# Two transformer stacks whose head turns one sequence before the first products, and the other three behind them

**Profiler page.** How to read it: one execution, slowest core, us unless ns; L and a number is a source line. 1 busy time by engine, 2 the same in 40 slices (tenths; PEclk the granted TensorE clock), 3 DMA queues, 4 the chain that set the end, 5 groups by cost and what they waited for, 6 DMA issues and landing times. The chain is left out here.

```text
span 3572.4 us, 155462 instructions
## 1 busy us (share of the span) xinstructions
PE 3361.6 (94%) x61986; PEld 2513.6 (70%) x61986; DVE 3340.5 (94%) x11899; ACT 2246.3 (63%) x4043; POOL 2705.4 (76%) x2440
## 2 busy tenths in 40 slices
PE   7799999999999999988699679999999999999997
PEld 4677777777777777763466467777777777777775
DVE  7899999999999999965799799999999999999995
ACT  2466777777676767654422156676767676777774
POOL 1698888888888888843244288888888888888882
PEclk9899999999999999998799699999999999999999
DMA  1122222222322222220000112222232222232222
GB/s 45 51 73 66 59 73 63 73 63 64 75 62 62 71 64 54 56 53 17 1 1 1 36 38 73 63 62 72 58 76 64 61 71 67 57 75 59 57 54 55
DMA packets 133393, 200.34 MB, mean 56 GB/s; under 512 B 36544, under 2 KB 67264, under 8 KB 132544
## 3 DMA queue, kind: packets, MB, share of 16 engines
q1 hardware_dynamic: 132672, 190.39, 21.7%
HBM read 38.21 MB, written 1.05 MB: 11 GB/s over the span
## 5 line engine op out<-in xcount | busy, mean ns | idle before, releaser
L621 PE MATMUL stack_work<-stack_w_qkv,stack_xst 128*128 128x256 f32 (+2 forms) x3858 | 1170.4, 433 | 19.9 <-ACT stack_sq L900 15.7
L1370 POOL TENSOR_TENSOR stack_roped<-stack_rot_c,stack_rot_s 128x512 f32<-128x512 f32 x768 | 979.4, 1287 | 225.1 <-PE stack_work L631 115.2
L1380 POOL TENSOR_TENSOR stack_roped<-stack_roped,stack_rnorm 128x512 f32<-128x512 f32 x768 | 790.8, 1043 | 159.3 <-DVE stack_rnorm L1147 159.3
L621 PEld LDWEIGHTS stack_work<-stack_w_qkv,stack_xst 128*128 128x128 f32 x3858 | 666.5, 195 | 182.6 <-issue 102.0
L900 ACT ACTIVATE stack_sq<-stack_work 128x512 f32<-128x512 f32 x768 | 458.1, 597 | 517.8 <-DVE stack_rot_s L1115 509.9
L1113 DVE TENSOR_TENSOR stack_rot_c<-stack_work,rot_tables 128x512 f32<-128x512 f32 x768 | 517.1, 673 | 22.3 <-PE stack_work L621 19.4
L1115 DVE TENSOR_TENSOR stack_rot_s<-stack_work,rot_tables 128x512 f32<-128x512 f32 x768 | 520.4, 678 | 0.0
L1124 DVE TENSOR_REDUCE stack_ssq<-stack_sq 128x8 f32<-128x512 f32 x768 | 513.0, 673 | 3.3
L1158 DVE CUSTOM_DVE_ANT_0 stack_s_m<-stack_bank_s,band 128x64 f32<-128x64 f32 x3072 | 469.3, 217 | 9.0 <-PE stack_bank_s L646 5.8
L631 PE MATMUL stack_work<-ident,stack_roped 128*128 128x128 f32 x3072 | 436.0, 278 | 17.4 <-ACT stack_sq L900 9.3
L631 PEld LDWEIGHTS stack_work<-ident,stack_roped 128*128 128x128 f32 x3072 | 353.3, 141 | 116.0 <-issue 78.8
(11 more groups left out here) (256 smaller groups left out, 5381.6 us busy)
## 6 DMA issues: line engine op xcount, KB each, us to landing
stack_p_pairs<-stack_p_turned SPq DMA_DIRECT2D x1536, 64.0 KB
stack_v_even<-stack_v_nat SPq DMA_DIRECT2D x384, 128.0 KB, 2.3
stack_w_qkv<-table_ffn_qkv SPq DMA_DIRECT2D x192, 96.0 KB
stack_w_o<-table_ffn_wo SPq DMA_DIRECT2D x12, 512.0 KB, 3.9
stack_w<-table_ffn_w SPq DMA_DIRECT2D x12, 384.0 KB, 3.3
stack_w<-table_ffn_w SPq DMA_DIRECT2D x12, 192.0 KB, 3.1
x_outer<-L_attn_a_X SPq DMA_DIRECT2D x4, 256.0 KB, 8.0
ret_xpos<-table_xpos SPq DMA_DIRECT2D x1, 1024.0 KB, 7.4
```

The costliest lines, as they stand in the source:

```text
L621: last = pe.matmul(bank[:, s], xst[:, g.row, P * T:P * (T + 1)], w_qkv[:, g.half, col:col + 512 // pieces], start=True, stop=True)
L1370: pool.tensor_tensor(roped[:, i, T % 2, :], rot_c[:, i % 2, :], rot_s[:, i % 2, :], ALU.add).then_inc(done["roped_" + c], 1)
L1380: pool.tensor_tensor(r, r, rnorm[:, T % 2, i, :].unsqueeze(2).broadcast_to([P, 8, HD]), ALU.mult).then_inc(done["united_" + c], 1)
```

**Old kernel.**

- time, median of 3 (lowest to highest): 3582.15 us (3579.5 to 3582.72)
- profiled execution: its own time, its span: 3574.18 us, 3572.4 us
- busy PE, DVE, POOL, ACT: 94%, 94%, 76%, 63%
- mean granted clock of TensorE: 0.971
- first stack: statistics begin, first product begins: 92.65 us, 106.28 us
- second stack: statistics begin, first product begins: 2037.77 us, 2051.40 us

**Task.**

```python
x = L0_attn_a_X
x = x + _L0_attn_a_ref(_layernorm(x), W_Q, W_K, W_V)
x = x + _L0_ffn_ref(_layernorm(x), ...)          # stack, first run
x = x + _L0_attn_b_ref(_layernorm(x), ...)
x = x + _L0_ffn_ref(_layernorm(x), ...)          # stack, second run

def _L0_ffn_ref(x, ...):
    for i in range(DEPTH):                       # DEPTH = 6
        # 16 heads of 64, windows of 32, q and k normalised and rotated
        x = attn_layer(shift_tokens(x), Wqkv[i], q_scale[i], k_scale[i], Wo[i]) + x
        x = ffn_layer(shift_tokens(x), ln_g[i], ln_b[i], W1[i], b1[i], W2[i], b2[i]) + x
    return x
```

**Modification.** Sequence 0 alone is transposed and copied before the slots begin. Sequences 1 to 3 are transposed by PE within slot 4, between q1 of tile 0 and q0 of tile 1, into banks of the scores and the output, and copied by ACT within slot 4 behind the squares of tile 0. PE waits for all four sequences, and for the constants, at the start of slot 5. Two memsets on which sequence 0 depends come first on DVE under a semaphore of their own; the one of `v_nat` moves from DVE to POOL. The statistics are taken for tiles 0 to 3, then 4 to 15. The first layer's weights are loaded in six pieces of 256 KB instead of 16 of 96 KB, the four of q and k first under their own semaphore, for which alone the first products wait.

```diff
-N_CONSTS = 8
+N_CONSTS = 6
...
+        def qkv_loaded(layer):
+
+            return 16 * (2 + 16 * (DEPTH - 1)) * run + 16 * (2 + 16 * layer)
...
-            for piece in range(16):
-                load_qkv(0, piece)
+            for c in CHUNKS:
+                columns = slice(512 * PARTS[c], 512 * (PARTS[c] + 1))
+                sp.dma_start(w_qkv[:, 0, columns], w["qkv"][0, :, columns]).then_inc(qk_first, 16)
+            for c in ("v1", "v0"):
+                columns = slice(512 * PARTS[c], 512 * (PARTS[c] + 1))
+                sp.dma_start(w_qkv[:, 0, columns], w["qkv"][0, :, columns]).then_inc(qkv_in, 16)
...
-                    pe.wait_ge(qkv_in, (g.layer + (layer0 + 1)) * 256)
+                    if g.layer == 0:
+                        pe.wait_ge(qk_first, 64 * (run + 1))
+                    else:
+                        pe.wait_ge(qkv_in, qkv_loaded(g.layer))
...
-                    last = pe.transpose(work[s][:, P * n:P * (n + 1)],
+                    last = pe.transpose((early[s] if s else work[0])[:, P * n:P * (n + 1)],
                                         natural(s)[:, P * n:P * (n + 1)], ident[:, :])
...
                     project(*at(4), "q1")
+                    if is_slot(N, 4):
+                        for s in range(1, BATCH):
+                            turn_in(s)
...
                 elif T == 1:
+                    if is_slot(N, 5):
+                        pe.wait_ge(consts_set, N_CONSTS * (run + 1))
+                        wait_x(pe, -1)
                     wait(pe, "mid_set", N - 11)
                     project(*at(4), "k0")
...
-            pe.wait_ge(consts_set, N_CONSTS * (run + 1))
-            for s in range(BATCH):
-                turn_in(s)
-            wait_x(pe, -1)
+            pe.wait_ge(x_zeroed, 2 * (run + 1))
+            turn_in(0)
             slots(pe, slot)
...
                     square(*at(4), "q1")
+                    if is_slot(N, 4):
+                        act.wait_ge(consts_set, N_CONSTS * (run + 1))
+                        for s in range(1, BATCH):
+                            enter(s)
                     exponent(*at(6), 1)
                     keep(*at(5), "q0")
                     guess(*at(4))
...
-            act.wait_ge(consts_set, N_CONSTS * (run + 1))
             act.preload_act_table_set(TABLE)
-            for s in range(BATCH):
-                enter(s)
+            enter(0)
             slots(act, slot)
...
-            for n in range(16):
-                dve.bn_stats(stats[:, n, :], xo[:, n, :]).then_inc(x_stats, 1)
-            dve.wait_ge(x_stats, 32 * run + 16)
-            for n in range(16):
-                dve.bn_aggr(meanvar[:, n, :], stats[:, n, :]).then_inc(x_stats, 1)
-            dve.memset(xst[64:P, :, 0:1], 0.0).then_inc(consts_set, 1)
-            dve.memset(mshift[64:P, :, 0:1], 0.0).then_inc(consts_set, 1)
-            dve.memset(v_nat[96:P, 3, :, :, :], 0.0).then_inc(consts_set, 1)
+            dve.memset(xst[64:P, :, 0:1], 0.0).then_inc(x_zeroed, 1)
+            dve.memset(mshift[64:P, :, 0:1], 0.0).then_inc(x_zeroed, 1)
+            for first, last in ((0, 4), (4, 16)):
+                for n in range(first, last):
+                    dve.bn_stats(stats[:, n, :], xo[:, n, :]).then_inc(x_stats, 1)
+                dve.wait_ge(x_stats, 32 * run + first + last)
+                for n in range(first, last):
+                    dve.bn_aggr(meanvar[:, n, :], stats[:, n, :]).then_inc(x_stats, 1)
             normed(0, 4)
             normed(4, 16)
-            wait_x(dve, -1)
             slots(dve, slot)
...
             inverse_std(1, 0, 4)
             inverse_std(2, 4, 16)
+            pool.wait_ge(x_rstd, 2 * run + 2)
+            pool.memset(v_nat[96:P, 3, :, :, :], 0.0).then_inc(consts_set, 1)
+            pool.wait_ge(consts_set, N_CONSTS * (run + 1))
             slots(pool, slot)
```

More of the change, by code:

```diff
@@ L416, in ffn_stack @@
         consts_set, x_var, x_stats, x_rstd = (entry[n] for n in ("consts_set", "x_var", "x_stats", "x_rstd"))
+        x_zeroed, qk_first = entry["x_zeroed"], loads["qk_first"]
         xn_nat, x_turned, x_back, pe_back, x_added = (entry[n] for n in (
@@ L571, in layer_loads @@
                         if n == 0:
-                            sp.wait_ge(qkv_in, 256 * layer + 256 * (layer0 + 1))
+                            sp.wait_ge(qk_first, 64 * (run + 1))
+                            sp.wait_ge(qkv_in, qkv_loaded(layer))
                             apart(sp, layer)
@@ L1013, in enter @@
                 act.wait_ge(x_turned, BATCH * run + s + 1)
-                act.copy(xst[0:64, s, 0:SEQ], work[s][0:64, :])
-                act.copy(xst[64:P, s, 1:SEQ + 1], work[s][64:P, :]).then_inc(done["x_set"], 1)
+                bank = early[s] if s else work[0]
+                act.copy(xst[0:64, s, 0:SEQ], bank[0:64, :])
+                act.copy(xst[64:P, s, 1:SEQ + 1], bank[64:P, :]).then_inc(done["x_set"], 1)
             def slot(N, T, G, at, of):
@@ L1399, in inverse_std @@
             def inverse_std(n, first, last):
-                pool.wait_ge(x_stats, 32 * run + 16 + last)
+                pool.wait_ge(x_stats, 32 * run + 2 * last)
                 cols = slice(first, last)
@@ L2498, in program @@
             "consts_set", "x_var", "x_stats", "x_rstd", "xn_nat", "x_turned", "x_back", "pe_back", "x_added")}
+        shared["entry"]["x_zeroed"] = ctx.enter_context(nc.semaphore("ffn_x_zeroed"))
+        shared["loads"]["qk_first"] = ctx.enter_context(nc.semaphore("ffn_in_qk_first"))
         shared["passed"] = ctx.enter_context(nc.semaphore("ffn_passed"))
```

**Predicted.** DVE was taken as the limit behind the stack heads (3.93 of 4 us busy); 5.4 us gained less 1.6 to 2.0 lost nets 3.4 to 3.8 us per stack, about 7 in all: 3575 us, range 3570.5 to 3579.5.

**Outcome.** The kernel needs nearly the same time, 0.2% less.

| | before | after |
|---|---|---|
| time, median of 16 runs each (lowest to highest) | 3578.78 us (3570.12 to 3586.37) | 3570.16 us (3565.93 to 3579.52) |
| ratio after to before, 95% interval | | 0.998 [0.9972, 0.9989] |
| profiled execution: its own time, its span | 3574.18 us, 3572.4 us | 3569.66 us, 3567.9 us |
| mean granted clock of TensorE | 0.971 | 0.971 |
| first stack: head starts, first product begins | 92.61 us, 106.28 us | 92.58 us, 100.84 us |

The kernel became faster by 0.2%, with an interval of 0.11% to 0.28%. The ratio times the 3582.15 us known at the prediction is 3575.0 us; the median of 3570.16 us belongs with the 3578.78 us that the kernel before took in the same runs.

A forecast was written before the change was run, and what follows sets the result against it.

The forecast's parts named there:

- The first product earlier by 5.4 us per stack: At each stack head: new copy order saves 4.3 us, v_nat memset moved to POOL about 1.1 us, together 5.4 us.
- That this gain passes whole into the fill: Behind the heads DVE is the limit, so whatever the fill gains or loses should reach the end almost unchanged.
- The weights are no limit: At the head: 1 MB at 212 GB/s takes 4.9 us, landing near 99.5 to 100 us, before a product at 100.9.
- The rival: At the heads: four 256 KB transfers complete only at about 106 us, first product as before, 3586 us; slower 0.04.
- 1.6 to 2.0 us given back per stack by the copies between tile 0 and tile 1: Six copies end near 120.2 us, then k0 of tile 1 takes 1.85 us; DVE reads it at 122.1, not 120.55.
- The sum: Over both stacks: net 3.4 to 3.8 us gained per stack, about 7 us in all, giving 3575 us.
- The clock can move it by 1 us or two: In the fill: clock grants can move the forecast gain by 1 us or two.

**Why the prediction was right, and which terms were not.**

Instants here are counted from the head's start, the first instruction of a stack. The fill is the stretch behind it in which the pipeline's stages come into use one by one. A rotation is DVE's multiplication of one product, a half of a tile's q or k, with the cosine table; the first four belong to tile 0 (k0, q0, k1, q1), the next four to tile 1 (q0, k0, k1, q1).

**The main cause.** The 0.2% come from the order at the two stack heads: the first products no longer wait for the copies of three sequences that they don't read. With all four sequences transposed and copied ahead of the first product again and everything else as changed, the kernel took 3578.27 us, a ratio of 1.0003 [0.9989, 1.0017] to the kernel before, against 0.998 [0.9972, 0.9989] for the change; with the order alone changed it took 0.9986 [0.9974, 0.9998]. In the traces the whole change is 2.6 us ahead in each stack at the eighth rotation (30.43 and 30.32 us instead of 33.02 and 32.95), 5.2 us together. The lead is 2.0 and 2.1 us at the 33rd rotation, 4.4 and 1.9 us at the last of each stack, and the two profiled executions differ by 4.5 us in all (3572.4 and 3567.9 us). The ratio says 7.2 us of 3578.78, with an interval of 3.9 to 10.0 that holds all of these.

**The first product earlier by 5.4 us per stack: right.** It came at 8.26 us instead of 13.67. Of it, 4.3 us were to come from the copies and 1.1 us from the memset taken off DVE; the first normalisation did come about 1.2 us earlier (97.21 us instead of 98.40).

**That this gain passes whole into the fill: wrong by 0.5 us.** The step was the equation of "first product" with "start of the fill". DVE still normalised tiles 4 to 15 when the product was there, and that took 3.68 us instead of 3.17, because the memset now ran on POOL at the same time. So the first rotation gained 4.9 us (10.99 instead of 15.85 us). Two of DVE's twelve operations took 1.05 and 0.86 us, all others about 0.34 us; with the memset back on DVE none took over 0.35 us. The Trainium skill, "SBUF — State Buffer", section "SBUF: two separate sides", says that DVE in a 2-port mode and GpSimd take one shared port pair as an exclusive lock for a whole instruction. By that rule, the two long operations end just behind the memset, and they do, at 101.03 and 101.10 us where the memset ended at 100.95. The section also says that the one that starts first keeps the pair; the trace has DVE's operation start first, by 0.02 us (99.97 and 100.00 us), and yet it was the one held up, so that part of the rule doesn't come out of these rows.

**The weights are no limit: right, for a reason other than the rate used.** The product followed the copy by 0.10 us. The rival, that the four large transfers land only at the end of the whole burst and the kernel becomes slower, did not happen. With the 16 small pieces put back, of which all must have landed, the first product came 1.1 us later, and DVE's first rotation 0.4 us later; whether by the size of the pieces or by the wait for all of them was not told apart. The prediction priced the large transfers at the 212 GB/s of the small ones. That rate is about the pace at which the small ones were issued, as the DMA queue's rows show, of the kernel before and of the changed one:

```profile
92.62 7.60 SPq L504 DMA_DIRECT2D stack_w_qkv<-table_ffn_qkv  x16
```

```profile
92.59 1.75 SPq L589 DMA_DIRECT2D stack_w_qkv<-table_ffn_qkv  x4
```

Sixteen issues in 7.60 us are 207 GB/s, and with the small pieces put back each landed 2.1 to 2.4 us after its own issue. The four large ones were all issued by 94.3 us and landed at most 5.0 us after their issue, so by about 98.9 us (the last was issued at 93.9), where the prediction had 99.5 to 100. The loads of the first layer don't wait for the constants in either kernel: the DMA queue waits for those only behind them.

**1.6 to 2.0 us given back per stack by the copies between tile 0 and tile 1: right in mechanism, and too small by the eighth rotation.** PE waited 2.32 us for the last copy, and k0 of tile 1 was rotated 1.8 to 1.9 us later than it could be; but two rotations on, the loss was 2.5 to 2.7 us. With the other three sequences transposed and copied one slot later, that came back: the eighth rotation came at 27.90 and 27.67 us instead of 30.43 and 30.32, and the kernel took 3563.73 us, a ratio of 0.9964 [0.9948, 0.998]. The term took k0 of tile 1 at the halved clock, 1.85 us; it ran at 1.0 and took 1.18 us. The lead over the kernel before fell only from 4.7 to 3.4 us there. The further 0.7 us come where k1 and q1 of tile 1 are made: in the changed kernel at the halved clock, with 3.75 us for 16 quarter products (0.5 granted, 1.2 GHz), in the other at 1.0, with 2.02 us. That the later place of the copies causes the better clock is not shown.

**The sum.** 5.4 - 1.8 = 3.6 us per stack was forecast, 4.9 - 2.3 = 2.6 us is what the traces show at the eighth rotation (the 2.3 us is the difference of the two), so 5.2 us rather than 7. That the measured ratio gives 7.2 us is in part luck and makes the forecast of 3575 us look better than its terms: nothing in the fill accounts for the last 2 us, which lie within the interval.

**The clock can move it by 1 us or two: right in size.** Where DVE is still normalising, PE's halved clock costs nothing: with PE kept at full clock through the first head by extra transposes, k0 and q0 of tile 0 took 2.02 us instead of 3.75 and none of the first nine rotations moved by more than 0.05 us. Where DVE waits for PE, it costs: in the kernel with the memset back on DVE, k1 and q1 of tile 0 took 3.75 us at 0.5 in the first stack and 2.02 us at 1.0 in the second, and the eighth rotation came at 32.68 and 30.80 us, 1.9 us apart in one and the same program. So a part of the 2.6 us per stack may be the clock's. It is the same in both stacks, and the mean granted clock of their first 33 us was 0.69 and 0.68, against 0.66 and 0.60 before; how much of it that is was not separated. Behind the fill a dip moves single executions as well: the kernel before is 1.7 us further behind between the 33rd and the 49th rotation of the profiled first stack, where its trace has a dip of 3.4 us that the changed kernel's has not.

**What to carry to other kernels.**

A pipeline's head is short when the first consumer waits only for its own slice; look at the last wait before the first product, and then ask again at the engine behind it, because the gain counts only from the first instruction of the engine that bounds the fill. Work put off out of the head needs a place where its engine is idle by the trace: here, by the traces, the copies placed one slot further on were worth as much again as the whole change (5.2 us at the eighth rotations), while between two tiles they gave back half of the 4.9 us gained. For differences of 0.1% set traces side by side from a common start, and the granted clock of the same stretch beside them, since it alone moved an instant by 1.9 us; one timed median could not rank variants whose fills differ by 2 us.

**What the runs showed of the hardware.**

**More PE instructions at the head made a steady part slower.** One kernel had, beside the change, 44 transposes of the identity at the head of each stack, whose results nobody reads. Their 88 instructions took 5.0 us, all hidden in PE's idle time, and the fill had the same instants; still the kernel took 3608.73 us, 31 us more than the kernel before in the same runs. In the profiled executions (3613.55 us, and 3569.66 us of the changed kernel) 36 us of the difference lie in the second stack (last rotation 1483.2 us behind the head's start instead of 1447.5) and 7 us in the first. PE's waits from 2250 to 3450 us, in the middle of the second stack, first of the changed kernel, then of the one with the transposes (columns: waited for, us in total, times, longest):

```profile
PE stack_bank_s L659 <- issue: 2.2, 6, 0.6
```

```profile
PE stack_bank_s L659 <- issue: 20.9, 20, 1.8
PE stack_bank_o L682 <- issue: 8.9, 18, 0.9
```

They are ends of idle time that no semaphore explains, within or ahead of the long runs of small matmuls, as here in the kernel with the transposes:

```profile
2382.71 1.50 PE L659 MATMUL stack_bank_s<-stack_k_t,stack_q_t 64*32 64x64 f32 x112
2385.43 0.35 PE L659 MATMUL stack_bank_s<-stack_k_t,stack_q_t 64*32 64x64 f32 x16 [1.22 <-issue]
```

112 matmuls of one group run through, then the last 16 come 1.22 us late. In the same stretch DVE's busy time fell from 1190.77 to 1154.70 us of 1200. In the trace each of the 21 such gaps over 0.5 us is followed within 2.2 us by a packet of a queue named "instruction", of which one comes every 4 us or so (278 in the 1200 us); the changed kernel has one such gap in this stretch. In the first stack, with the same 44 transposes, such waits came to only 1.6 us from 250 to 1500 us. That PE ran out of instructions in the second, because the added ones moved the stream against the work, fits this, but was not tried, and why the first stack was spared is open. A probe added to PE here has a price far from where it stands.

**Clock.** The granted clock knew two levels in every trace, 0.5 and 1.0. In the changed kernel it fell to 0.5 at 3.8 us behind the first head's start, while PE was idle. With the 44 transposes there, which kept PE busy for the first 5.0 us, it stayed at 1.0 until 14.0 us, and fell then, with PE idle for 4.42 us.
